# Mamba scan: the products of u and B of both channel halves as one VectorE instruction over two PSUM banks

### Which function is being tuned?

```python
dt = softplus(x_dbl[..., :DT_RANK] @ dt_proj_w.T + dt_proj_b)
Bm = x_dbl[..., DT_RANK:DT_RANK + D_STATE]      # D_STATE = 16
Cm = x_dbl[..., DT_RANK + D_STATE:]
dA = exp(dt[..., None] * A)                     # 256 channels x 16 states
dBx = (dt * x)[..., None] * Bm[:, :, None, :]
def step(h, inputs):                            # scan over time
    dA_t, dBx_t, C_t = inputs
    h = dA_t * h + dBx_t
    return h, einsum('bdn,bn->bd', h, C_t)
y = ys + x * D
```

### What does the change do?

bx and Bp become one PSUM tensor of 5 banks, BX, with Bp its last three. One instruction of 2 x 512 columns writes both products of a state: its output is a view of two banks, one of the first two and one of the last three, and B is read twice through a broadcast view. Both scans of the previous state follow it. Before broadcasting the row of state Q, TensorE also waits until the products of state Q-1 have been made. BLK is 512, HALF 2, NS 16, UB 32 and BRING 3.

```diff
--- before.py
+++ after.py
@@ -1218,8 +1218,8 @@
         ring = sb("ring", [P, 4, 2 * BLK])
 
         Y = ph.ps("Y", [P, HALF, BLK])
-        bx = ph.ps("bx", [P, 2, BLK])
-        Bp = ph.ps("Bp", [P, BRING, BLK])
+        BX = ph.ps("BX", [P, 2 + BRING, BLK])
+        Bp = BX[:, 2:2 + BRING, :]
         O = ph.ps("O", [P, BLK])
 
         crow = nc.dram_tensor(f"{tag}_crow", (4, NS, BLK), F32, kind="Internal").ap()
@@ -1296,6 +1296,7 @@
                     if Q % NS == 0:
                         pe.wait_ge(s_bcs, Q // NS + 1)
                     wait(pe, s_scan, 2 * (Q - BRING) + 2)
+                    wait(pe, s_bx, 2 * Q)
                     if Q == 0:
                         pe.wait_ge(s_rest, 2)
                     pe.matmul(Bp[:, Q % BRING, :], sel[:, Q % NS, :], bcs[:, Q // NS % 4, :], start=True, stop=True)\
@@ -1531,8 +1532,12 @@
                     for h in range(HALF):
                         dve.tensor_tensor(ys[:, h, c, :], zs[:, h, c, :], Y[:, h, :], ALU.mult).then_inc(s_g, 1)
 
+                def banks(Q):
+                    first, second = Q % 2, 2 + Q % BRING
+                    return BX[:, first:second + 1:second - first, :]
+
                 def product(G):
-                    return bx[:, G // 2 % 2, :] if G % 2 == 0 else Bp[:, G // 2 % BRING, :]
+                    return BX[:, G // 2 % 2, :] if G % 2 == 0 else Bp[:, G // 2 % BRING, :]
 
                 def scan(G):
                     b, g = G // UB, G % UB
@@ -1566,19 +1571,23 @@
                     uses = uses_of(b)
                     for v in range(NS):
                         if has_scan(b):
-                            for h in range(HALF):
-                                G = b * UB + 2 * v + h
-                                dve.wait_ge(s_B, b * NS + v + 1)
-                                if G == UB:
-                                    scan(G - 1)
-                                if G % UB == 0:
-                                    dve.wait_ge(s_u, 2 * (b + 1))
-                                dve.tensor_tensor(product(G), u[:, b % 2, h, :], Bp[:, G // 2 % BRING, :],
-                                                  ALU.mult).then_inc(s_bx, 1)
-                                if G not in (0, UB):
-                                    scan(G - 1)
-                            if G == NB * UB - 1:
-                                scan(G)
+                            Q = b * NS + v
+                            if Q == NS:
+                                scan(2 * Q - 2)
+                                scan(2 * Q - 1)
+                            if v == 0:
+                                dve.wait_ge(s_u, 2 * (b + 1))
+                            dve.wait_ge(s_B, Q + 1)
+                            wait(dve, s_scan, 2 * Q - 3)
+                            dve.tensor_tensor(banks(Q), u[:, b % 2, :, :],
+                                              Bp[:, Q % BRING, :].unsqueeze(1).broadcast_to([P, HALF, BLK]),
+                                              ALU.mult).then_inc(s_bx, 2)
+                            if Q not in (0, NS):
+                                scan(2 * Q - 2)
+                                scan(2 * Q - 1)
+                            if Q == NB * NS - 1:
+                                scan(2 * Q)
+                                scan(2 * Q + 1)
                         if (b, v) in RETURNS:
                             n, group = RETURNS[b, v]
                             returned(n)
```

### What did one profiled run look like?

The page is one execution under the profiler, slowest core; times in us unless marked ns, Lnnn a source line. Parts: engine busy times, 40 slices in busy tenths (PEclk is TensorE's granted clock), DMA queues, the critical chain, the costliest instruction groups (busy, mean ns, idle before and its releaser), DMA issues. The chain is left out here.

```text
span 3059.6 us, 38531 instructions
## 1 busy us (share of the span) xinstructions
PE 2543.2 (83%) x11128; PEld 1670.1 (55%) x11128; DVE 2343.7 (77%) x4111; ACT 1750.6 (57%) x3004; POOL 1427.0 (47%) x1514
## 2 busy tenths in 40 slices
PE   6899277878889888776899599769988889887999
PEld 5777143333334334225777488645656556554887
DVE  6698379999999999996698544578778777774444
ACT  3487355546556656632487455437777667765555
POOL 2475678888888888872475530121111111210000
PEclk7899588999899999996899799969999999997999
DMA  2156222222222222221156200000000000001000
GB/s 68 35 153 128 73 65 68 70 67 73 66 69 74 74 69 77 72 63 40 35 157 124 73 25 1 12 1 1 1 1 2 2 1 2 1 1 39 7 8 14
DMA packets 99373, 146.10 MB, mean 48 GB/s; under 512 B 12892, under 2 KB 50524, under 8 KB 98980
## 3 DMA queue, kind: packets, MB, share of 16 engines
q1 hardware_dynamic: 82052, 98.41, 10.9%
q0 software_dynamic: 16608, 44.78, 6.7%
q10 hardware_dynamic: 512, 0.53, 0.1%
HBM read 124.78 MB, written 18.87 MB: 47 GB/s over the span
## 5 line engine op out<-in xcount | busy, mean ns | idle before, releaser
L1664 POOL TENSOR_TENSOR a_hc<-a_H,a_cb 128x512 f32<-128x512 f32 x512 | 622.9, 1228 | 170.7 <-DVE a_H L1552 164.7
L1364 PE MATMUL a_Y<-a_hc,ident 128*128 128x512 f32 x1024 | 531.1, 631 | 49.6 <-POOL a_hc L1664 45.8
L2104 DVE TENSOR_REDUCE a_mx<-a_W 128x1 f32<-128x512 f32 (+3 forms) x768 | 396.9, 550 | 153.5 <-PE a_W L1908 101.3
L2010 ACT ACTIVATE a_pt<-a_W 128x512 f32<-128x512 f32 (+3 forms) x768 | 353.0, 492 | 222.2 <-PE a_W L1921 219.0
L1471 ACT ACTIVATE a_dA<-a_dt,a_aneg 128x512 f32<-128x512 f32 x512 | 341.5, 714 | 239.9 <-DVE a_H L1552 130.3
L1364 PEld LDWEIGHTS a_Y<-a_hc,ident 128*128 128x128 f32 x1024 | 185.9, 196 | 292.3 <-POOL a_hc L1664 185.1
L1921 PE MATMUL a_W<-a_Q,a_K 128*128 128x512 f32 (+3 forms) x768 | 301.7, 398 | 4.7 <-issue 2.5
L2252 POOL TENSOR_TENSOR a_spare<-a_zero 128x1 f32<-128x1 f32 x128 | 26.0, 203 | 576.1 <-ACT a_pt L2010 576.1
L1905 PE MATMUL a_W<-a_K,a_Q 128*128 128x512 f32 (+3 forms) x768 | 272.6, 362 | 11.3 <-DVE a_mx L2104 11.0
L1301 PE MATMUL a_Bp<-a_bcs,a_sel 128*128 128x512 f32 x256 | 175.4, 687 | 113.5 <-DVE a_H L1552 112.8
L411 ACT ACTIVATE m_raw<-m_U,m_wg 128x512 f32<-128x512 f32 x248 | 174.3, 704 | 117.1 <-PE m_U L306 110.1
(11 more groups left out here) (314 smaller groups left out, 6377.7 us busy)
## 6 DMA issues: line engine op xcount, KB each, us to landing
a_cb<-a_crow SPq DMA_DIRECT2D x256, 256.0 KB, 3.2
m_orows<-m_yt SPq DMA_DIRECT2D x46, 256.0 KB, 2.5
t_wst<-ternary_w SPq DMA_DIRECT2D x22, 256.0 KB, 2.8
m_xrows<-m_pool SPq DMA_DIRECT2D x16, 256.0 KB, 2.3
m_xg<-m_xrows,m_gidx POOLq DMA_INDIRECT x184, 3.2
out<-x SPq DMA_DIRECT2D x8, 256.0 KB, 2.3
m_wg<-moe_ws SPq DMA_DIRECT2D x2, 516.0 KB, 4.4
a_hc<-mamba_conv_rows SPq DMA_DIRECT2D x1, 1024.0 KB, 5.1
```

Source lines behind the costliest of these rows:

```text
L1364: pe.matmul(Y[:, h, :], ident[:], hc[:, g % HCRING, :], start=False, stop=v == NS - 1).then_inc(s_y, 1)
L1664: pool.tensor_tensor(hc[:, G % HCRING, :], H[:, s, span], cb[:, v % RING, :], ALU.mult).then_inc(s_hc, 1)
L2010: act.activation(pt[:, u % PR, 0:BLK - r * P], W[:, 3 + u % 3, 0:BLK - r * P], ACT.Exp).then_inc(s_exp, 1)
L2104: dve.tensor_reduce(dst, W[:, s % 3, 0:min(BLK, (t + 1) * P - c * BLK)], AX, ALU.max)\
```

### How fast was the old version?

| what | value |
| --- | --- |
| measured time, median of 3 | 3076.52 us |
| profiled execution | 3061.55 us, span 3059.6 us |
| TensorE busy | 2543.2 us (83%) |
| VectorE busy | 2343.7 us (77%) |
| ScalarE busy | 1750.6 us (57%) |
| GpSimd busy | 1427.0 us (47%) |
| product of u and B (L1576, into bx) | 256 x 676 ns, 173.0 us |
| broadcast of B (L1301) | 256 x 687 ns, 113.5 us idle before them |
| hc on GpSimd (L1664) | 512 x 1228 ns, 622.9 us |

### Faster or slower?

Change in run time: +1.3%.

The kernel after the change takes 3114.73 us (median of 6 runs, 3109.48 to 3121.43), against 3076.38 us of the kernel before, run beside it. The ratio is 1.0126, with a 95% interval of 1.0109 to 1.0143: 38 us slower. The prediction had the side right (+12 us), and its range of 3063 to 3112 us ended 2.7 us too low.

A forecast was written before the change was run, and what follows sets the result against it. VectorE was taken to bound the scan stage; +27 us of waits from TensorE's late broadcasts less 12 us saved by double products gave +15, taken as +12 for partly hidden waits: 3088 us, range 3063 to 3112.

The forecast's parts named there:

- VectorE bounds the scan stage: Scan stage: VectorE is busy 197.66 of the 200 us from 900 to 1100, so savings there are all on the path.
- A double product of 1024 columns saves 0.046 us a state: VectorE's products: one of 1024 columns takes about 1.12 us instead of 1.16 for two, 12 us over 256 states.
- TensorE now has 5.6 us for a stretch: TensorE: two broadcasts and other work must fit before VectorE does two pairs of scans and one product; late broadcasts cost +27 us.
- two convolutions in a row: TensorE, seven blocks: two successive states with a convolution miss the 5.6 us by 1.4 us, 10 us in all.
- a convolution is followed by the opening of Y in seven blocks: TensorE: the opening adds four fp32 matmuls after a convolution, at most 1.88 us, 12 us in all.
- at half clock: Some stretches of the kernel at half clock add about 5 us.
- The first block, and blocks that already wait for Y, hide part of it: Those blocks' existing waits hide part of TensorE's new waits, so +15 us is taken as +12.
- Nothing else was in the sum: Whole kernel: the sum held +27 us of new broadcast waits and 12 us saved by double products, +15, taken as +12.
- the term of 12: TensorE: the 12 us for a convolution followed by the opening of Y, at most 1.88 us in each of seven blocks.
- the places that were priced: Late broadcasts: two convolutions in a row 10 us, convolution then opening of Y 12, half clock about 5; +27 in all.

### Why the direction was right and the size was a third

The forecast was +12 us; measured were +38.3 us (3076.38 to 3114.73 us). The main cause is that the change takes away the time that VectorE's products leave to the engines they depend on, in two ways of about the same size: TensorE's new wait costs 27.3 us (with it taken out, by another layout of the banks, the kernel took 3087.45 us instead of 3114.73), and the new order of products and scans costs 25.3 us (with the order alone in the old kernel it took 3100.83 us instead of 3075.52). The double product gives back 9.0 to 13.4 us. Taken one after the other, order, double product, wait, they sum to 25.3 - 13.4 + 27.3 = 39.2 us.

- *VectorE bounds the scan stage, so what is added or saved there counts in full.* Right. It was busy 197.66 of 200 us before and 184.66 after, and the difference is waits of its products. Over the whole stage its waits in front of products and for the broadcast grew from 60.9 to 119.6 us and the stage from 997.8 to 1040.4 us.
- *A double product of 1024 columns saves 0.046 us a state, 12 us in all.* Right, and a little too low. The state went from 3.42 to 3.35 us in steady stretches, and the kernels that differ in the double product alone differ by 13.4 us without the new wait and by 9.0 with it. In busy time the products fell from 345.3 us to 310.2, which is not what is gained: neighbours overlap, and from start to start two take 1.18 us and the double one 1.12. The Trainium skill, in "VectorE: DVE Perf Modes", section "The TRN2 errata", puts VectorE's fixed cost of an instruction at 120 cycles for a source in PSUM and 58 for one in SBUF, both with the output in SBUF; at 0.96 GHz that is an estimate of 0.125 and 0.060 us. The product reads one of each and writes to PSUM; the 0.06 us between 1.18 and 1.12 here agrees with the second and not with the first.
- *TensorE now has 5.6 us for a stretch that it could begin some 3 us earlier before, so broadcasts come late after two convolutions in a row (10 us), where a convolution is followed by the opening of Y in seven blocks (12 us), and at half clock (5 us); +27 us.* Right in mechanism, and near in size for these places. The products waited 7.2 us in front of state 9, behind two convolutions; 11.3 us in front of state 4 in those seven blocks; and 8.2 us in other states, six of whose seven places had a granted clock of 0.50 to 0.82 of full speed in the 8 us before. That is 26.7 us, and the kernel before had none of it. (By the prediction's own numbers the term of 12 should be 13.) The 5.6 us hold the new order as well as the new wait, so these 27 us are not to be set beside the 27.3 us that the wait alone costs on top of the new order; that these two numbers agree is chance.
- *The first block, and blocks that already wait for Y, hide part of it, so that 27 - 12 becomes +12.* Wrong, and the first step that failed. The first block did hide its own (5.7 us before and 6.0 after), but it was not in the sum. The blocks that already wait for Y are the eight that run backward in time, and they had no cost in the sum. There the opening of Y has four matmuls and not two: it took 5.13 us in block 7, where the prediction had at most 1.88 for an opening, and the broadcasts for states 3 and 4 were 6.75 us apart without any convolution. The waits at state 4 of these blocks went from 11.1 to 26.0 us: +14.9 us instead of -3.
- *Nothing else was in the sum.* The second step that failed. That both scans of a state now stand behind the product was counted in the lead of the broadcasts, but the wait for u from GpSimd was put at nothing. Before 12 of the 16 blocks the first product waits for u, and two scans that could run in that time stand behind it, so the wait into block 12 went from 1.99 to 4.00 us. Over the 16 blocks these waits grew by 17.0 us. With the two scans put ahead of the product (in the kernel without TensorE's new wait) they were back to those of the kernel before, and the kernel was 1.7 us slower than that one, which is within its noise, instead of 11.9. The rest of the order's 25.3 us remained, with 29.9 us of waits for the broadcast against 16.8 before: a product comes 1.8 us sooner after the scan that releases TensorE (6.76 us instead of 8.55, counted from the programs; 7.08 instead of 8.76 us in one place of the traces).
- *The range.* Its top of 3112 us was 24 us above the forecast. The two terms that were missing are 14.9 and 17.0 us, so that it couldn't hold both.

With them the sum comes out: 26.7 for the places that were priced, 0.3 for the first block, 14.9 for the backward ones and 17.0 for u, less 15.6 that products and scans save from start to start, is 43.3 us, where the stage grew by 42.6 and the median by 38.3.

The wait was put in for the way in which the banks were laid out. The Trainium skill, in "PSUM — Partial Sum Buffer", section "PSUM bank collisions raise a hardware error", has the accesses of two engines to PSUM guarded by bank and quadrant (a quadrant is 32 partitions). The broadcast of a state and the products of the state before are in different banks, but the first and last bank of the product's view enclose that of the broadcast in one state of three; with the banks in the order of the rows 1, 0, 4 and the other halves in 2 and 3 they never do, and without the wait the kernel took 27.3 us less. No run here has two engines in one bank at once, and none leaves the wait out with the old layout, so whether it was needed there is not shown.

### What carries over to other kernels?

When instructions of the bounding engine are merged, price the new order and not only the instruction: for each thing it waits for, count the work that stands between the event that releases the supplier and the instruction that needs it, before and after, and do it for each kind of block that the program has, as the supplier's work differs between them. Work that stood behind a wait for another engine belongs ahead of it. The gain of a merge is read from start to start, not from busy time, and a small one (0.065 us of 3.42 a state) is lost with a few waits of 2 us.

### What did the runs show that was not expected?

The order of two products and two scans on the same engine, with the same instructions and the same 3.42 us a state, moved the time by 25.3 us (0.8%). And the same semaphore wait cost 27.3 us with the double product, 22.9 us with two single products in the same order, and 74.1 us in the old order, where it left TensorE about 5.6 us of lead in the new order and about 4.45 us in the old one, by the programs (5.83 and 4.72 us at one place of the traces): the price of a wait is that of the lead that it leaves. A double product over two banks that mostly do not adjoin, with half of its output in place over its own input, ran at the rate of the single one: 1.12 us from start to start for 1024 columns against 1.18 for two of 512.
